# Final layer norm of the tower, for six of eight groups, taken in the tower's last layer

## What was changed

Groups 0 to 5 get their final norm in the tower's last layer, in the unit two behind: `final_stats(g - 2)` after step 0 of unit g, `final_shift(g - 2)` after step 1, `final_scale(g - 2)` after step 5, with `final_rstd(g - 2)` at the head of GpSimd's unit. The loops of that layer are written out on VectorE and GpSimd. In the attention phase the first norm remains for groups 6 and 7 alone, and four clearings of GpSimd go from the phase's start to step 2.

```diff
+            def final_rstd(g):
+                pool.wait_ge(f_mv_done, g * GT + GT)
+                pool.tensor_scalar(f_veps[:], f_mv[:, :, 1], EPS, None, ALU.add).then_inc(f_veps_done, 1)
+                pool.wait_ge(f_veps_done, g + 1)
+                pool.wait_ge(f_out, g * GT)
+                pool.tensor_tensor(f_rstd[:], f_veps[:], half[:].to_broadcast([P, GT]), ALU.pow).then_inc(f_rstd_done, 1)
...
+                if final and g >= 2:
+                    final_rstd(g - 2)
                 if not last and not head:
                     ln_rstd(2 * k + 1)
...
-            with pool.Fori(0, NG - 1) as g:
-                pool_unit(L - 1, g)
-            pool_unit(L - 1, NG - 1, last=True)
+            for g in range(NG - 1):
+                pool_unit(L - 1, g, final=True)
+            pool_unit(L - 1, NG - 1, last=True, final=True)
...
+            def final_stats(g):
+                dve.wait_ge(x_ready, 2 * NG + 2 * ((L - 1) * NG + g + 1))
+                dve.wait_ge(f_mv_done, g * GT)
+                for t in range(GT):
+                    dve.bn_stats(f_stats[:, t, :], x[:, g * GT + t, :]).then_inc(f_bn, 1)
+                dve.wait_ge(f_bn, g * GT + GT)
+                dve.wait_ge(f_sub, g * GT)
+                dve.wait_ge(f_veps_done, g)
+                for t in range(GT):
+                    dve.bn_aggr(f_mv[:, t, :], f_stats[:, t, :]).then_inc(f_mv_done, 1)
+
+            def final_shift(g):
+                dve.wait_ge(f_mv_done, g * GT + GT)
+                for t in range(GT):
+                    xx = x[:, g * GT + t, :]
+                    dve.scalar_tensor_tensor(xx, xx, f_mv[:, t, 0:1], lnf_sb[:, 0, :], ALU.subtract, ALU.mult).then_inc(f_sub, 1)
+
+            def final_scale(g):
+                dve.wait_ge(f_rstd_done, g + 1)
+                for t in range(GT):
+                    dve.wait_ge(f_sub, g * GT + t + 1)
+                    xx = x[:, g * GT + t, :]
+                    dve.scalar_tensor_tensor(xx, xx, f_rstd[:, t:t + 1], lnf_sb[:, 1, :], ALU.mult, ALU.add).then_inc(f_out, 1)
...
                     ssm_dve(k, l, g, f, par, last, turn)
+                    if final and g >= 2:
+                        if f == 0:
+                            final_stats(g - 2)
+                        if f == 1:
+                            final_shift(g - 2)
+                        if f == 5:
+                            final_scale(g - 2)
                 mlp_add(k - 1, g - 1)
...
-            layer(L - 1, last=True)
+            for g in range(1, NG):
+                unit(L - 1, (g, g % 2), last=(g == NG - 1), final=True)
```

In the attention phase (`DONE` is 6):

```diff
-            for n in range(1, NC):
-                pool.memset(r[n - 1][:], 0.0).then_inc(S["rest_zero"], 1)
-            pool.memset(un[:], 0.0).then_inc(S["u_zero"], 1)
...
+                if s == 2:
+                    for n in range(1, NC):
+                        pool.memset(r[n - 1][:], 0.0).then_inc(S["rest_zero"], 1)
+                    pool.memset(un[:], 0.0).then_inc(S["u_zero"], 1)
...
-                    if b is not None:
+                    if b is not None and 2 * b + gi >= DONE:
                         rstd_of(2 * (2 * b + gi))
...
-                    if b is not None:
+                    if b is not None and 2 * b + gi >= DONE:
                         stats_of(2 * (2 * b + gi))
                     b = batch_at(s, -5 + 2 * gi)
                     if b is not None:
-                        tower_norm(2 * b + gi)
+                        if 2 * b + gi >= DONE:
+                            tower_norm(2 * b + gi)
                         stats_of(2 * (2 * b + gi) + 1)
```

More of the change, by code:

```diff
@@ L64, in tower @@
         decay = sb("decay", [P, GT, T])
+        f_stats = sb("f_stats", [P, GT, 6])
+        f_mv = sb("f_mv", [P, GT, 2])
+        f_veps = sb("f_veps", [P, GT])
+        f_rstd = sb("f_rstd", [P, GT])
         st_d = sb("st_d", [P, NH2, DM])
@@ L96, in tower @@
         UY = [bank(f"UY{i}") for i in range(2)]
+        f_bn = sem("f_bn")
+        f_mv_done = sem("f_mv_done")
+        f_veps_done = sem("f_veps_done")
+        f_rstd_done = sem("f_rstd_done")
+        f_sub = sem("f_sub")
+        f_out = sem("f_out")
         ld_ids = sem("ld_ids")
@@ L194, in ln_rstd, with pool_unit @@
                 pool.tensor_tensor(rstd[:], veps[:], half[:].to_broadcast([P, GT]), ALU.pow).then_inc(rstd_ready, 1)
-            def pool_unit(l, g, last=False, head=False):
+            def final_rstd(g):
[4 more added lines that the diff above has]
+                pool.tensor_tensor(f_rstd[:], f_veps[:], half[:].to_broadcast([P, GT]), ALU.pow).then_inc(f_rstd_done, 1)
+            def pool_unit(l, g, last=False, head=False, final=False):
                 k = l * NG + g
+                if final and g >= 2:
+                    final_rstd(g - 2)
                 if not last and not head:
@@ L502, in _, with unit @@
                     w2_chunk(0, s)
-            def unit(l, g, last=False, turn=False):
+            def final_stats(g):
[19 more added lines that the diff above has]
+                    dve.scalar_tensor_tensor(xx, xx, f_rstd[:, t:t + 1], lnf_sb[:, 1, :], ALU.mult, ALU.add).then_inc(f_out, 1)
+            def unit(l, g, last=False, turn=False, final=False):
                 g, par = g
@@ L678, in attention @@
     NB = NG // 2
+    DONE = NG - 2
     ORDER = (2, 3, 0, 1, 4, 5)
@@ L681, in attention, with norms @@
     FIRST, LAST = -6, SPAN * (NB - 1) + LAG + 17
+    def norms(m, ln):
+        return m if m < DONE else 2 * m - DONE + ln
     def group_at(s, rel):
@@ L784, in rstd_of @@
                 m, ln, at = n // 2, n % 2, n % 4
-                pool.wait_ge(S["mv"], n * GT + GT)
+                c = norms(m, ln)
+                pool.wait_ge(S["mv"], c * GT + GT)
                 pool.tensor_scalar(veps[:, at], mv[:, at, :, 1], EPS, None, ALU.add).then_inc(S["veps"], 1)
[L787 to L792, removed]
+                pool.wait_ge(S["veps"], c + 1)
+                if m >= 2 and ln == 1:
+                    pool.wait_ge(S["hn"], (m - 1) * GT)
                 pool.tensor_tensor(rstd[:, at], veps[:, at], half[:].to_broadcast([P, GT]), ALU.pow).then_inc(S["rstd"], 1)
             def shift_of(m):
-                pool.wait_ge(S["rstd"], 2 * m + 2)
+                pool.wait_ge(S["rstd"], norms(m, 1) + 1)
                 pool.wait_ge(S["nmr"], m)
@@ L915, in normed @@
                 act.wait_ge(S["tr_done"], 2 * m)
-                act.wait_ge(S["fin2"], m * GT + GT)
+                if m >= DONE:
+                    act.wait_ge(S["fin2"], (m - DONE) * GT + GT)
                 for t in range(GT):
@@ L1065, in stats_of @@
                 m, ln = divmod(n, 2)
-                if ln == 1:
-                    dve.wait_ge(S["fin2"], m * GT + GT)
-                dve.wait_ge(S["mv"], n * GT)
+                c = norms(m, ln)
+                if ln == 1 and m >= DONE:
+                    dve.wait_ge(S["fin2"], (m - DONE) * GT + GT)
+                dve.wait_ge(S["mv"], c * GT)
                 for t in range(GT):
                     dve.bn_stats(stats[:, t, :], xt(m, t)).then_inc(S["bn"], 1)
[L1071 to L1076, removed]
+                dve.wait_ge(S["bn"], c * GT + GT)
+                if m >= 2:
+                    dve.wait_ge(S["nmr"], m - 1)
                 for t in range(GT):
@@ L1080, in tower_norm @@
             def tower_norm(m):
-                dve.wait_ge(S["rstd"], 2 * m + 1)
+                c = (m - DONE) * GT
+                dve.wait_ge(S["rstd"], norms(m, 0) + 1)
                 at = 2 * (m % 2)
@@ L1086, in tower_norm @@
                 for t in range(GT):
-                    dve.wait_ge(S["fin1"], m * GT + t + 1)
+                    dve.wait_ge(S["fin1"], c + t + 1)
                     dve.scalar_tensor_tensor(xt(m, t), xt(m, t), rstd[:, at, t:t + 1], lnf_sb[:, 1, :], ALU.mult, ALU.add).then_inc(S["fin2"], 1)
```

## The program it belongs to

```python
def tower(tokens, ...):                       # 32 sequences of 128 tokens, 256 channels
    x = emb[tokens] + pos_emb[:T][None]
    for l in range(4):
        x = x + ssm(layernorm(x, ln1_s[l], ln1_b[l]), A_diag[l], B[l], C[l], D[l])
        h = layernorm(x, ln2_s[l], ln2_b[l])
        h = gelu(einsum('btd,df->btf', h, w1[l]) + b1[l])
        x = x + einsum('btf,fd->btd', h, w2[l]) + b2[l]
    return layernorm(x, lnf_s, lnf_b)

h = tower(x, ...)
h = h + attn(_layernorm(h), ...)
h = h + ffn(_layernorm(h), ...)
```

## Where the time went without the edit

| what | value |
|---|---|
| time, median of 3 runs (lowest to highest) | 1960.89 us (1953.09 to 1963.34) |
| profiled execution: its time / its span | 1957.73 us / 1956.0 us |
| busy over the span: PE, DVE, ACT, POOL | 82%, 65%, 44%, 29% |
| 913 to 954 us (tower, last layer): PE / DVE busy, granted clock | 40.84 / 25.28 of 41 us, 1.00 |
| 1036 to 1077 us (start of the attention): PE / DVE busy, clock | 17.68 / 23.63 of 41 us, 0.60 |
| 1118 to 1140 us: PE / DVE busy, clock | 17.83 / 13.25 of 22 us, 0.50 |
| 1200 to 1240 us: PE / DVE busy, clock | 31.83 / 32.40 of 40 us, 0.79 and 0.89 |
| final norm of one group on DVE, from 1035.80 us on: statistics, aggregates, differences, scalings | 1.41, 0.38, 1.67, 1.66 us |
| statistics of the attention's norm, one group | 1.41 and 0.38 us |
| POOL's first four clearings (`r` three times, `u`), 1035.76 to 1039.38 us | 2.73 and 0.95 us |

### One profiled run, no edit

One profiled execution on the slowest core, in us unless ns is written; L12 is line 12 of the kernel. 1 busy time (PEld: TensorE's weight loads), 2 busy tenths in 40 slices (PEclk: granted clock), 3 DMA queues, 4 the chain that ended last, 5 costly groups with the idle time before them and its releaser, 6 DMA issues. The chain is left out here.

```text
span 1956.0 us, 34008 instructions
## 1 busy us (share of the span) xinstructions
PE 1600.4 (82%) x11108; PEld 1435.5 (73%) x11108; DVE 1271.2 (65%) x2850; ACT 864.5 (44%) x1508; POOL 562.6 (29%) x635
## 2 busy tenths in 40 slices
PE   2599999999999999999994667877878566637990
PEld 2588988989889888898884556766767465637990
DVE  4466667566676666766645579588796765555765
ACT  2255466555564555655543433433324212423550
POOL 5422122222231221322212211213212212673551
PEclk9699999999999999999996767868978767558995
DMA  5300001000010000000000000000000000544548
GB/s 134 80 1 0 0 12 44 1 0 0 12 44 1 0 0 1 1 1 0 0 1 23 1 1 1 1 1 2 1 0 1 1 1 21 178 141 125 159 142 279
DMA packets 54934, 68.97 MB, mean 35 GB/s; under 512 B 10240, under 2 KB 47872, under 8 KB 54816
## 3 DMA queue, kind: packets, MB, share of 16 engines
q1 hardware_dynamic: 45216, 43.25, 7.3%
q0 software_dynamic: 8448, 23.15, 3.9%
q10 hardware_dynamic: 1152, 1.06, 0.2%
HBM read 42.05 MB, written 25.38 MB: 34 GB/s over the span
## 5 line engine op out<-in xcount | busy, mean ns | idle before, releaser
L599 PEld LDWEIGHTS ACC<-w_w,g_w 128*128 128x128 f32 x3072 | 389.4, 188 | 43.0 <-DVE g_w L457 17.8
L599 PE MATMUL ACC<-w_w,g_w 128*128 128x256 f32 x3072 | 405.4, 282 | 13.0 <-DVE g_w L457 12.7
L585 PE MATMUL MID<-h,w_w 128*128 128x512 f32 x1536 | 404.8, 398 | 11.4 <-DVE h L386 11.4
L311 ACT ACTIVATE g_w<-MID,col 128x512 fp32r<-128x512 f32 x256 | 176.2, 688 | 384.9 <-PE MID L585 377.7
L457 DVE TENSOR_TENSOR g_w<-gfull,g_w 128x512 fp32r<-128x512 f32 x256 | 179.6, 702 | 239.3 <-ACT gfull L312 239.0
L585 PEld LDWEIGHTS MID<-h,w_w 128*128 128x128 f32 x1536 | 271.0, 189 | 59.8 <-DVE h L386 12.2
L192 POOL TENSOR_SCALAR veps<-mv 128x4 f32<-128x4 f32 x64 | 22.9, 358 | 662.8 <-DVE mv L374 662.7
L312 ACT ACTIVATE gfull<-MID,col 128x512 f32<-128x512 f32 x256 | 174.3, 681 | 0.0
L206 POOL TENSOR_TENSOR x<-x,b_bc (+2 forms) x128 | 132.5, 1063 | 55.1 <-DVE hn L380 55.1
L386 DVE TENSOR_TENSOR h<-full,h 128x512 fp32r<-128x512 f32 x128 | 101.3, 791 | 54.7 <-ACT full L262 51.8
L261 ACT ACTIVATE h<-TR,col 128x512 fp32r<-128x512 f32 x128 | 99.8, 780 | 53.0 <-PE TR L545 43.1
(11 more groups left out here) (241 smaller groups left out, 2892.8 us busy)
## 6 DMA issues: line engine op xcount, KB each, us to landing
xs<-slots SPq DMA_DIRECT2D x80, 129.0 KB
st_w<-w SPq DMA_DIRECT2D x8, 1024.0 KB, 7.2
ys<-slot_out SPq DMA_DIRECT2D x16, 512.0 KB, 6.5
gu_w<-wgu SPq DMA_DIRECT2D x16, 256.0 KB, 4.6
out<-x SPq DMA_DIRECT2D x8, 512.0 KB, 7.3
dn_w<-wd SPq DMA_DIRECT2D x16, 128.0 KB, 4.7
slot_out<-y,dest_i POOLq DMA_INDIRECT x80, 2.5
slots<-pad SPq DMA_DIRECT2D x9, 129.0 KB, 4.6
```

The lines of the kernel that those rows point to most:

```text
L311: act.activation(g_w[:, m, HI, :], MID[m][:], ACT.Gelu, bias=column(l, 8 + f)).then_inc(gelu_done, 1)
L585: last = pe.matmul(MID[m][:], w1_w[:, a, h, fs], h2[par][:, b, h, :], start=(i == 0), stop=(i == 5))
L599: last = pe.matmul(o, g_w[:, m, a, tok], w2_w[:, b, f, :], start=(f == 0 and i == 0 and t % 2 == 0), stop=(f == NF - 1 and i == 2), skip_g ...
```

## On the chip

The kernel now needs 0.72% less time.

| | change | kernel before |
|---|---|---|
| time, median of 8 runs (lowest to highest) | 1941.88 us (1932.99 to 1945.16) | 1954.91 us (1950.44 to 1963.34) |
| ratio, 95% interval | 0.9928 [0.9909, 0.9947] | |
| the same two kernels, a second comparison (12 and 23 runs) | 1940.03 us; 0.9941 [0.9917, 0.9965] | 1949.21 us |

The change makes the kernel 13.0 us faster by the medians (1954.91 - 1941.88). In the second comparison it is 9.2 us faster by the medians (1949.21 - 1940.03). The page of the changed kernel: span, busy time with its share and the number of instructions, then busy tenths in 40 slices for TensorE and its granted clock in tenths of full speed.

The account below looks back on a forecast made before the run. TensorE was taken to pace the tower's last layer, and the first group's norm to lie on the chain at the attention's start. 7 + 12 - 2 = 17 us gave 1944 us, range 1930 to 1956.

Parts of the forecast that it names:

- 7 us from the start of the attention: Attention's start: without the first group's norm the chain starts about 5.8 us earlier; the second group's gives about 1 more.
- 12 from groups 2 to 5: Attention, behind the taps: norm and statistics of four groups, roughly 3 us a group on the path, 12 us gained.
- less 2 for the tower: Tower's last layer: 2 us allowed in all for about 5.1 us of VectorE work added to each of six units.
- the moved work would fit in VectorE's gaps: Tower's last layer: additions after steps 0 and 1 fit gaps of 2.59 and 2.14 us; the third was expected to fit.
- the 1.3 of the forecast: Tower's last layer, after step 5: the added 1.7 us puts the low part of chunk 6 off by about 1.3 us.
- four times 3 is 12 us: Groups 2 to 5: about 5.1 us stands where VectorE would wait 1.94 us; roughly 3 us a group on the path.
- The step ahead of it, with the first statistics alone: Attention, groups 2 to 5: the separate step of first statistics fits a gap of VectorE and gives nothing.
- The way to a slower kernel that was named: Tower units: additions don't fit, TensorE waits, six times 5.1 us go on, about 1980 us; slower by over 0.5%: chance 0.05.

## Review

### Why the forecast of the time held, and where its terms were wrong

The forecast was 1944 us, 17 us below the 1960.89 of the first three runs: 7 us from the start of the attention, 12 from groups 2 to 5, less 2 for the tower. The kernel takes 1941.88, 13.0 us below the 1954.91 of all eight runs of before, and 9.2 us below in the second comparison. So the time was met within 2.1 us partly because the three runs that it started from lay 6.0 us above the median of all eight; the gain itself was forecast 4 to 8 us too large.

**The main cause is the start of the attention.** The final norms of the first two groups lay on the chain between the barrier and the first tap product of the attention's convolution. With them taken in the tower, that first tap product (the first tap) comes 21.32 us behind the tower's last addition, and it was 28.25; in all six executions of kernels with this part it was 21.3 to 21.9. A kernel that moved these two groups alone and left four in the attention took 1941.06 us against 1949.85 beside it, 8.8 us less, ratio 0.9942 [0.9915, 0.997], where the full change has ratios of 0.9928, 0.9924 (with its clearings at the start) and 0.9941. That kernel has the last layer's loops written out as well, and by the traces they are 2.65 us of it; with the loops alone written out the first tap stayed at 28.26 us. The forecast of 7 us for the start was right, and so was its reasoning, 5.8 us for the first group's norm and about 1 for the second's: ScalarE ended its weight copies at 1046.17 and normalised at 1046.20, which is 12.07 us behind the tower's last addition where it was 17.87, 5.80 us earlier, and from there to the first tap it takes 9.25 us and not 10.38, another 1.13. What the forecast did not see is that about 1.5 of the 5.8 us were one operation of GpSimd, the shift, which took 1.79 us beside a subtraction of VectorE and takes 0.25 now. The GpSimd clearings that the change also moved play no part: with them back at the start the first tap stood at 21.76 us, and the shift was still there 2.8 us before ScalarE took it.

**The tower, forecast as a loss of 2 us, was a gain of 2.3.** This is the term with the wrong sign. That the moved work would fit in VectorE's gaps was right: with six groups in the tower the last layer's stretch is 229.1 us, with none, but the loops written out, 228.8, so the norms cost 0.3 us. That writing out the loops would itself give something was not in the forecast. It gives 2.65 us (231.44 to 228.79, with nothing else changed): VectorE's wait for GpSimd's root falls from 1.03 to 0.33 us in a unit, TensorE then finds its low part in time, and the unit takes 29.44 and not 29.87 us. The root is shorter where it starts ahead of a subtraction of VectorE (1.04 us) than where it starts behind it (1.33 to 1.56 us), and writing the loops out changed that order (why is not shown, nor was the order changed by itself). One length was off without harm: the scalings took 2.61 us, not 1.7, beside GpSimd's additions to `x`, so the low part behind them came 2.2 us later in the unit than before, not the 1.3 of the forecast, and was still done 0.5 us before TensorE took it.

**The step that failed is "four times 3 is 12 us" for groups 2 to 5.** It said that norm and statistics of a group, 5.1 us, stand where VectorE would otherwise wait about 2 us, so that some 3 us a group lie on the path. For groups 2 and 3 it was right where the norms stood. Timeline of the kernel before, VectorE between tap 1 and tap 2 of group 1, and of the changed kernel:

```profile
1107.22 2.27 DVE L1103 SCALAR_TENSOR_TENSOR cv<-bk,cw,cv 128x508 f32<-128x508 f32 x3
...
1109.40 1.66 DVE L1085 SCALAR_TENSOR_TENSOR x<-x,mv,lnf_sb 128x256 f32<-128x256 f32 x4
...
1110.98 1.67 DVE L1088 SCALAR_TENSOR_TENSOR x<-x,rstd,lnf_sb 128x256 f32<-128x256 f32 x4
...
1112.68 1.41 DVE L1070 BATCH_NORM_STATS2 stats<-x 128x6 f32<-128x256 f32 x4
...
1114.42 2.27 DVE L1103 SCALAR_TENSOR_TENSOR cv<-bk,cw,cv 128x508 f32<-128x508 f32 x3
```

```profile
1098.08 2.30 DVE L1162 SCALAR_TENSOR_TENSOR cv<-bk,cw,cv 128x508 f32<-128x508 f32 x3 [0.38 <-ACT cv L997]
...
1100.29 1.40 DVE L1131 BATCH_NORM_STATS2 stats<-x 128x6 f32<-128x256 f32 x4
...
1102.51 2.30 DVE L1162 SCALAR_TENSOR_TENSOR cv<-bk,cw,cv 128x508 f32<-128x508 f32 x3 [0.41 <-ACT cv L997]
```

VectorE had no idle time in the first, and the step took 7.20 us; it takes 4.43. The step ahead of it, with the first statistics alone, was forecast to give nothing and gives 0.9 us (5.12 to 4.23). Over the four taps 29.60 us became 23.4 to 24.3 us in all five traces that have these groups in the tower, 5.3 to 6.2 us for two groups, forecast 6. For groups 4 and 5 it was wrong. In their steps TensorE and ScalarE also run the chain of the solved blocks and the output product. Without the norms VectorE is 5 us ahead after two taps, and then waits 7.53 us for ScalarE's copy, where it had waited 3.68; from tap 0 to tap 3 about 3 us are left of the 6 (24.0 to 24.3 us against 26.9 to 27.4). The forecast took one step of the convolution, read at the attention's start, for all of them.

**And of these local gains only a part arrived in the time.** Locally they add up to 2.3 + 6.9 + 6 + 3, about 18 us, and the medians show 13.0 and, in the second comparison, 9.2. The four later groups together come out at 3.6 us by the medians of one chip (1941.06 with two groups, 1937.45 with six and the clearings first), and a kernel with four groups took 1934.40 us on one chip and 1941.42 on another, where six took 1940.03. Behind the first tap TensorE's clock goes between its two levels many times, and where it is low differs between executions of one kernel (granted 0.72 over the 117.59 us from the first tap of group 2 to that of group 4, and 0.79 over the same work, 109.88 us long, in another execution): the attention of the changed kernel took 605.9 us in one and 594.5 in another, with the output product of one group at 7.09 and 3.79 us. The spread is larger than what the four groups are worth. Whether the clock takes back a part of the gain on the average, or the intervals (4 to 5 us to each side) merely hide it, stays open; the mean granted clock of the runs, 0.871 with six groups and 0.872 and 0.873 before, differs too little to tell.

So the forecast time was near for reasons that are partly luck: beside the high median of the three runs that it started from, the tower came out 4 us better than forecast, and groups 4 and 5 at least 3 us worse. The way to a slower kernel that was named, additions that don't fit and cost 5.1 us in each unit, didn't occur: six groups cost 0.3 us together.

### What to carry to other kernels

Here work moved out of a phase paid in full where it had stood alone on a chain, behind a barrier; within a pipeline read step by step what the engine would wait for next, since every step has another partner, and the price of one step doesn't hold for the next. Where a change also writes out a loop, run that alone: here it gave 2.65 us in the trace, beside 13.0 us for the whole by the medians. Where a small operation of GpSimd lies on the chain, look at what VectorE runs beside it: here a root took 1.04 or 1.55 us according to which of the two engines started a few hundredths of a microsecond ahead. And where one engine's clock moves, compare two traces of the same kernel before a difference of some microseconds is given to the change.

### What the runs showed that was not expected

- Two executions of the same kernel differ by 11.4 us in the attention (605.9 and 594.5 us), and two of the four-group kernel by 16.0 (600.2 and 616.2), while the way to the first tap repeats within 0.2 us (21.32 and 21.46; 21.52 and 21.44) and the tower's last layer within 0.03 us.
- With the hardware loops on VectorE and GpSimd written out a unit took 29.44 us and not 29.87, and VectorE's wait for a root of GpSimd 0.33 us and not 1.03. The root took 1.04 us where it started 0.02 to 0.03 us ahead of a subtraction of VectorE, and 1.33 to 1.56 us where it started 0.03 to 0.25 us behind it, in a loop or written out.
- GpSimd's operation for the shift, on 128x4 elements, took 1.79 us where it started 0.03 us behind a subtraction of VectorE of 1.73 us, and 0.24 or 0.25 us in 62 other cases.
- Four scalings of 128x256 elements took 2.61 us on VectorE beside additions of GpSimd, and 1.66 us alone.
